# State-space slots: where VectorE's mixes stand, and where half of an output product stands

**Profiler page.** The page is one execution under the profiler, slowest core; times in us unless marked ns, Lnnn a source line. Parts: engine busy times, 40 slices in busy tenths (PEclk is TensorE's granted clock), DMA queues, the critical chain, the costliest instruction groups (busy, mean ns, idle before and its releaser), DMA issues. The chain is left out here.

```text
span 2261.0 us, 43811 instructions
## 1 busy us (share of the span) xinstructions
PE 2124.2 (94%) x13681; PEld 1685.8 (75%) x13681; DVE 1575.2 (70%) x3408; ACT 1266.4 (56%) x2754; POOL 1414.6 (63%) x1248
## 2 busy tenths in 40 slices
PE   4878999999999999999999998999989989999997
PEld 2446777777777777777777776877744779999997
DVE  5778888888888888888888884676766853333332
ACT  2456777777777777777777772222235653333332
POOL 1325777777777777777777775777764624444443
PEclk9999999999999999999999999999999999999999
DMA  9854445545554455454545544886473065232221
GB/s 321 333 135 119 135 144 147 152 137 146 145 156 135 144 148 151 139 146 143 150 140 145 141 133 140 254 268 217 151 261 118 1 222 137 48 50 47 46 46 24
DMA packets 193458, 328.83 MB, mean 145 GB/s; under 512 B 49043, under 2 KB 135188, under 8 KB 192980
## 3 DMA queue, kind: packets, MB, share of 16 engines
q1 hardware_dynamic: 135972, 227.40, 34.1%
q0 software_dynamic: 26640, 53.38, 9.1%
q10 hardware_dynamic: 30624, 45.25, 6.5%
HBM read 240.19 MB, written 86.53 MB: 145 GB/s over the span
## 5 line engine op out<-in xcount | busy, mean ns | idle before, releaser
L1014 DVE SCALAR_TENSOR_TENSOR m_cv<-m_hp,conv,m_cv 128x256 f32<-128x256 f32 x864 | 416.7, 482 | 112.2 <-ACT m_cv L913 91.0
L840 POOL TENSOR_TENSOR m_er<-m_er,m_cT 128x1024 f32<-128x1024 f32 x128 | 302.3, 2362 | 43.7 <-DVE m_ar L1021 43.7
L951 ACT ACTIVATE m_ar<-m_ar,m_ta 128x128 f32<-128x128 f32 x1024 | 318.9, 391 | 0.8
L1102 PE MATMUL m_hp<-xnT,wpj 128*128 128x259 f32 x1152 | 304.7, 387 | 7.8 <-PEq L145 4.5
L1110 PE MATMUL m_gp<-xnT,wpj 128*128 128x256 f32 x1024 | 268.2, 384 | 11.2 <-ACT m_gT L931 11.2
L1538 PE MATMUL e_u<-e_xgT,xnT 128*128 128x128 f32 x2272 | 266.9, 276 | 1.0 <-ACT xnT L1476 1.0
L1102 PEld LDWEIGHTS m_hp<-xnT,wpj 128*128 128x128 f32 x1152 | 214.1, 192 | 68.7 <-issue 28.3
L1538 PEld LDWEIGHTS e_u<-e_xgT,xnT 128*128 128x128 f32 x2272 | 260.9, 193 | 1.3 <-ACT xnT L1476 1.2
L847 POOL TENSOR_TENSOR m_hdd<-m_hdt,m_tb 128x512 f32<-128x512 f32 x128 | 131.0, 1043 | 193.6 <-DVE m_hdt L1029 193.6
L931 ACT ACTIVATE m_gT<-m_gp,bias 128x256 f32<-128x256 f32 x256 | 121.4, 474 | 230.6 <-PE m_gp L1110 178.5
L1161 PE MATMUL m_out<-wo,m_gT 128*128 128x256 f32 x1024 | 242.9, 380 | 0.0
(11 more groups left out here) (338 smaller groups left out, 4260.8 us busy)
## 6 DMA issues: line engine op xcount, KB each, us to landing
m_ar<-acum_rows_dram SPq DMA_DIRECT2D x512, 128.0 KB
m_er<-eacum_rows_dram SPq DMA_DIRECT2D x128, 512.0 KB, 4.3
rows_by_slot<-blank_rows ACTq DMA_DIRECT2D x1, 18576.0 KB, 81.0
e_xg<-rows_by_slot ACTq DMA_DIRECT2D x131, 129.0 KB
m_xrow<-xn_rows SPq DMA_DIRECT2D x32, 512.0 KB, 5.1
arena<-y_rows SPq DMA_DIRECT2D x16, 1024.0 KB, 7.2
arena<-in_w SPq DMA_DIRECT2D x5, 1024.0 KB
wpj<-in_w_proj SPq DMA_DIRECT2D x1, 4352.0 KB, 23.6
```

Source lines behind the costliest of these rows:

```text
L840: g.tensor_tensor(er[:, t], er[:, t], middle(cT[:, t * P:(t + 1) * P], HQ), ALU.mult).then_inc(scaled.sem, 1)
L951: ins = a(row, row, ACT.Exp, bias=ta[:, t, q * HQ + h:q * HQ + h + 1])
L1014: v_.scalar_tensor_tensor(o, hp[n % 2][:, j:j + BLK], conv[:, c, j:j + 1], o, ALU.mult, ALU.add).then_inc(tapped.sem, 1)
L1102: ins = mm(hp[n % 2][:, 0:PW], w_proj[:, kd, col:col + P], xpad[:, kd, ds(i * BLK, PW)], start=kd == 0, stop=kd == KD - 1)
```

**Old kernel.**

| | before |
|---|---|
| median time | 2259.94 us (3 runs, 2259.93 to 2260.1) |
| profiled execution | 2262.73 us, its span 2261.0 us |
| TensorE busy, whole span | 94% |
| VectorE busy, whole span | 70% |
| GpSimd busy, whole span | 63% |
| ScalarE busy, whole span | 56% |
| 600 to 675 us, four slots of one block: TensorE busy | 73.07 us of 75 |
| the same: VectorE, GpSimd, ScalarE busy | 62.77, 57.23, 56.16 us |
| the same: granted TensorE clock | 1.00 |

**Reference program.**

```python
proj = x @ W_in.T + b_in                 # gate, hBC, dt
conv = sum((xp[:, i:i + S, :] * conv_w[:, i] for i in range(K)))   # 4 taps
hBC = silu(conv)                         # h (2048), B (128), C (128)
dt = softplus(dt + dt_bias);  h = h * dt[..., None];  Adt = A * dt
Lmat = exp(segsum(A_c))
M = (C_c . B_c) * Lmat                   # "mix": inside the chunk
Y_diag = M . h_c                         # inside
states = B_decay . h_c, carried from chunk to chunk    # update, age, grow
Y_off = (C_c . states) * exp(A_cum)      # from_state
y = Y_diag + Y_off + D * h
g = y * silu(gate)
g = g * rsqrt(mean(g * g)) * norm_w
return g @ W_out.T + b_out               # project_out
```

**Change tried.** VectorE's first mix moves from the head of the slot to behind the third `keep` (and the projection taps that go with it), its second mix behind the fourth. GpSimd's `scale` of the first step no longer waits for the mixes. TensorE's `project_out` takes a range of chunks: chunks 0 and 1 of the former slot's second product come behind the third and the fourth gate projection, ahead of the turns, and chunks 2 and 3 stay where the whole was. ScalarE runs four exponentials of the second step ahead of the last `first_tap`, where it ran two (HQ is 8, CQ 4).

```diff
@@ -882,7 +882,6 @@
                                                     xrow[:, t, r, :], None).then_inc(s_scat[t], 16)
                     if u:
                         i, q = u
-                        mixed.wait(pool, i, q * TB + TB)
                         scale(i, q, 0)
                         weigh(i, q, 0)
                         weigh(i, q, 1)
@@ -967,7 +966,7 @@
                             first_tap(w[0], soon[c])
                         if c == 1 and v:
                             square(*v, 1)
-                    for t, lead in enumerate((1, 2)):
+                    for t, lead in enumerate((1, HQ // 2)):
                         if w:
                             exps(*w, t, range(0, lead))
                             first_tap(w[0], late[t])
@@ -1071,14 +1070,15 @@
                         turned.wait(dve, i, 2)
                         upd.wait(dve, i, 0)
                         v_.tensor_copy(btok[:], src).then_inc(turn_kept.sem, 1)
-                    if u:
-                        mix(*u, 0)
-                        mix(*u, 1)
                     for c in range(CQ):
                         if u:
                             keep(*u, c)
                         if soon[c] is not None:
                             taps(w[0], soon[c])
+                        if u and c == 2:
+                            mix(*u, 0)
+                    if u:
+                        mix(*u, 1)
                     if w:
                         taps(w[0], late[0])
                     if u:
@@ -1151,16 +1151,17 @@
                                  start=False, stop=True, skip_group_check=True)
                     ins.then_inc(diag.sem, 1)
 
-                def project_out(i, q, t):
+                def project_out(i, q, t, chunks=range(CQ)):
                     s = q * TB + t
                     gated.wait(pe, i, s + 1)
                     if s == 0:
                         mok.wait(pe, i, 0)
-                    for c in range(CQ):
+                    for c in chunks:
                         cc = q * CQ + c
                         ins = mm(out_ps[:, t * D:(t + 1) * D], gT[:, q % 2 * CQ + c, t * P:(t + 1) * P], w_out[:, cc, :],
                                  start=s == 0 and c == 0, stop=cc == CH - 1, skip_group_check=True)
-                    ins.then_inc(outd.sem, 1)
+                    if chunks[-1] == CQ - 1:
+                        ins.then_inc(outd.sem, 1)
 
                 def add_up(i):
                     folded.wait(pe, i, 2 * TB)
@@ -1181,6 +1182,8 @@
                                 turn(u[0], 1)
                         if soon[c] is not None:
                             project(w[0], soon[c])
+                        if v and c >= 2:
+                            project_out(*v, 1, range(c - 2, c - 1))
                         if u:
                             if u[1] == 1 and c == 0:
                                 ss_kept.wait(pe, u[0], 0)
@@ -1194,7 +1197,7 @@
                     if w:
                         project(w[0], late[1])
                     if v:
-                        project_out(*v, 1)
+                        project_out(*v, 1, range(CQ // 2, CQ))
                     if u:
                         from_state(*u, 1)
                         inside(*u, 1)
```

**Forecast.** TensorE's product order was taken to set the pace, with some other engines' results just in time. Slot terms -0.4 + 0.25 + 0.25 + 0.8 = +0.9 us per block, times 16 about +14 us, gave 2274 us (2250 to 2291).

**After the run.** The edit cost 2.5% of the run time.

The changed kernel takes 2319.55 us (median of 4 runs, 2316.74 to 2321.66), against 2260.02 us of the kernel before beside it: the ratio is 1.0252, with a 95% interval of 1.0230 to 1.0275.

What follows compares the result with a forecast made beforehand.

Steps and rivals of the forecast that it cites:

- TensorE's waits for the kept chunks go away: TensorE's 30.1 us of waits in 800 us vanish: about 1.5 us in the first slot, 0.4 in second and third.
- The fourth kept chunk comes 0.6 us later: On VectorE, a 1.2 us mix ahead delays it 0.6 us in slots two and three, about 1.5 in the fourth.
- GpSimd's chain: After the fourth kept chunk: weighings 2.05 us, ageing 1.04, second scaling 2.37, ending 0.45 us before the second state product.
- Per block +0.9 us: Sum over the four slots of a block: -0.4 + 0.25 + 0.25 + 0.8 us; 16 blocks give about +14 us.
- the forecast's 0.25 us: Second and third slots: slack ahead of the second state product is used up, so it starts 0.25 us later.
- In the first slot the state product comes 0.9 us earlier: First slot: fourth chunk 0.5 us earlier, state product 0.9 us; VectorE leaving the slot before late costs about 0.5.
- Strongest way to the other side: First slot keeps 0.9 us, others about 0.1 each, about 2240 us; chance of over 0.2% faster 0.25.

**Why the prediction was wrong.**

The prediction was 2274 us, between 2250 and 2291; it was right that the kernel gets slower and through which chain, and short by 45.5 us: the sum had no term for what a mix and GpSimd's weighing or ageing do to each other.

**The main cause** is that VectorE's second mix (`mix`, 1.22 us), put behind the fourth kept chunk (`keep`), runs at the moment at which that chunk releases GpSimd, and the two engines' instructions hold each other up. Two weighings (`weigh`) took 2.96 us instead of 2.05 in three slots of four. In the fourth slot, where convolution taps come first, the mix met the second weighing and the ageing (`age`) behind it, and the ageing took 2.02 us instead of 1.04. GpSimd's chain of weighing, ageing and scaling (`scale`) ends the wait ahead of TensorE's second state product (`from_state` of the second step), so this chain grew by 0.9 to 1.0 us in each slot. With the mixes one place earlier each, so that a mix still delays the fourth chunk and none meets the weighing, the kernel took 2260.78 us instead of 2319.55, and one block 75.29 us instead of 78.88. With the first mix at the head of the slot and the second left beside the weighing, it took 2307.99 us.

Point by point:

- *TensorE's waits for the kept chunks go away, worth some 35 us.* They went: weight loads of the transposes waited 30.1 us for VectorE's chunk in 800 us before, and no such wait is left among those from 400 to 1200 us. But the 35 us (its terms, 1.5 + 0.4 + 0.4 us in 16 blocks, give 37) never reached the end, since TensorE then waits at the second state product: 78.0 us of its weight loads' time in 800. The forecast had this for every slot but the first, which was to keep 0.4 us.
- *The fourth kept chunk comes 0.6 us later in the second and third slots, about 1.5 us in the fourth, 0.5 us earlier in the first.* Measured: 0.51 us in the second, 0.50 in the third, 1.38 in the fourth, and 0.55 earlier in the first. This step held.
- *GpSimd's chain takes two weighings of 2.05 us, ageing of 1.04 and scaling of 2.37, with 0.45 us to spare.* This is the step that failed. These lengths were read where VectorE did nothing that disturbs them, and carried over to a place where a mix runs beside them. The collision is a term of its own that the sum lacked: about 0.9 us in three slots and 1.0 in the fourth, 3.7 us per block. The trace of the kernel before already showed the effect, at other instructions: VectorE's gating product (L1053, both inputs in SBUF) took 691 ns undisturbed and up to 1783 where GpSimd was at work, and GpSimd's adding of squares (L864) took 1261 ns or, begun during a gating product, 1722 to 1767:

```profile
603.09 0.78 DVE L1053 TENSOR_TENSOR m_gT<-m_gT,m_y 128x512 f32<-128x512 f32 x1
603.28 1.73 POOL L864 TENSOR_TENSOR m_sqacc<-m_sqacc,m_sq 128x512 f32<-128x512 f32 x1
...
622.22 1.28 POOL L864 TENSOR_TENSOR m_sqacc<-m_sqacc,m_sq 128x512 f32<-128x512 f32 x1
622.28 1.77 DVE L1053 TENSOR_TENSOR m_gT<-m_gT,m_y 128x512 f32<-128x512 f32 x1
```

- *Per block +0.9 us.* Measured: 3.86. In the second and third slots the forecast's 0.25 us does not follow from its own terms: 0.6 us less 0.45 us to spare is 0.15, a small slip beside the missing term. The forecast plus the collision would be 4.6; the difference is 0.15 us in each of the second, third and fourth slots, where the slots after all grew that much less, and 0.3 us in the first.
- *In the first slot the state product comes 0.9 us earlier, of which lateness of VectorE costs 0.5.* It came 0.06 us earlier: the chunk's 0.55 us went into the longer weighing, while VectorE's lateness moved the first transpose of that slot by only 0.13 us. Behind the state product another 0.27 us went, as TensorE waited 0.84 us instead of 0.45 for the sum of squares that GpSimd forms behind its scaling. So the first slot, counted at -0.4 us, took 0.21 us more.
- *Strongest way to the other side: 2240 us, if GpSimd's scaling is not the last release and VectorE recovers its lag by the end of the fourth slot.* The scaling was the last release. When the second scaling was moved ahead of the weighing, with everything else as in the changed kernel, it took 2247.14 us. So the first condition was the one that counted. But the gain came in other places than forecast: against the kernel before, the first slot won 0.8 us and the second and third 0.4 each, while the fourth slot lost 0.5 and VectorE left it late (the next block's first transpose came 0.57 us later).

Of the two main parts of the change, the moved mixes with the output product whole took 2314.72 us; the split product with both mixes at the head of the slot took 2268.49 us, 1.0023 of the kernel before. The split gave nothing, as its two chunks stand ahead of the transposes that feed the fourth kept chunk, which then came 0.86 us later in the fourth slot, and so GpSimd's chain started later. The two small parts, GpSimd's first scaling freed of its wait for the mixes and ScalarE's longer lead, were not undone by themselves; they were in place with the split product in the kernel that took 2260.78 us, so they hold no large part of the loss.

**What to carry to other kernels.**

When an instruction is moved in time, its price is not only its own length: ask what the other engines run at that moment, here GpSimd beside VectorE, and do not carry a duration over to a place where the two overlap if it was read where they did not. A wide spread from minimum to maximum of one instruction, as the gating product's 691 to 1783 ns in the kernel before, tells that such meetings cost time. An engine that is busy for 63% of the span can still end the wait of the busiest one; follow its chain from the result that releases it to the consumer, and see how much is free at the end (0.45 us here). The cheap repair here was to take from that chain what does not depend on its start: one scaling moved ahead turned a loss of 59.5 us into a gain of 0.74%.

**What the runs showed of the hardware.**

A VectorE instruction with two inputs in SBUF (the mix: `m_ar` and `m_gm`) and an elementwise GpSimd instruction held each other up, whichever came first, by nearly the whole time for which they met: a weighing that began 0.16 us behind a mix, with 1.05 us of the mix to come, took up to 1955 ns instead of 1041; a mix that began with 0.78 us of a weighing to come took 1.86 us instead of 1.22; an ageing that began with 1.12 us of a mix to come took 2.02 us instead of 1.04. Convolution taps, which take one of their two inputs from PSUM, left a weighing beside them at 2.04 us for two. The Trainium skill, "SBUF — State Buffer", section "Who interferes with whom", says that a VectorE instruction with two SBUF inputs contends with a GpSimd instruction that reads SBUF, that one with at most one SBUF input and outside the 2-port modes does not, and that the later one is held until the first has finished. The traces agree on the first two, with the numbers above, and nearly on the third: the later one grew by some 0.14 us less than the time for which the two met. That a shared port is the reason is the page's statement, and no run here looked at the port itself.

The Trainium skill, "Perfetto Trace Analysis", section "GPSIMD Engine Instruction", warns that the length of a GpSimd instruction in a profile is unreliable, and advises the spacing from start to start. Here both say the same: from the start of the first weighing to that of the ageing there are 2.92 us in the changed kernel's second slot (673.11 to 676.03) and 2.00 us before (655.17 to 657.17).
